# Set-up loads with waits of their own, GpSimd work at odd steps, and expert weights in 4 KB runs

### What is the reference?

```python
mod = (_silu(c) @ wmod).reshape(2, 6, 1, -1)
sa, ca, ga, sb, cb, gb = (mod[:, n] for n in range(6))
ga = (2 * (ga >= 0) - 1) * jnp.maximum(jnp.abs(ga), 0.25)      # gb likewise
h = _layernorm(x) * (1 + ca) + sa
Q, K, V = h @ Wq + bq, h @ Wk + bk, h @ Wv + bv                # reshaped to (2, 16, 4096, 16), Q and K times 1/16
A = softmax(einsum('neax,nebx->neab', Q, K), axis=2)           # over a
x = x + ga * (einsum('neab,neax->neax', A, V).reshape(...) @ Wo + bo)
h = _layernorm(x) * (1 + cb) + sb
logits = h @ Wg + bg; top 2 of 8, weights by softmax
mixed = sum over the two of w * (relu(h @ W1[e] + b1[e]) @ W2[e] + b2[e])
x = x + gb * (gamma * layernorm(mixed + h) + beta)
```

### Which lines change?

- The set-up loads are put in another order, with seven counters in place of one; Wo, Wg and the row vectors are issued by ScalarE, and wmod is loaded in two parts.
- TensorE makes the first third of the modulation for both batches, then the rest of batch 0, then block 0's turn, Q and K, then the rest of batch 1, then V. Block 0 is normalised with rows of batch 0 that are taken alone. ScalarE takes V after the rounding of q and k.
- GpSimd's first normalisation, scatter and bias go one step later; the combining of a block's expert rows starts on an odd step, its normalisation two steps later than before, and the combines stand 14 steps apart, not 13.
- W1, W2 and b1 are loaded with neighbouring rows on one partition (4 KB runs for W1 and W2), and `xs` and `w1s` are read by TensorE with strides of 2 and 4 elements.

```diff
         free = max(free, JOB_AT["Y", FIRST_JOB[g + 1] - 1] + 3, NT + TABLE_READY + 3 if g == NG - 2 else 0)
+        free += (free + 1) % 2
         at.append(free)
-        free += 13
+        free += 14
     return at
...
 COMBINE_AT = combine_tiles()
-T_END = max(COMBINE_AT[-1] + 13, JOB_AT["Y", NJ - 1] + 2)
+T_END = max(COMBINE_AT[-1] + 14, JOB_AT["Y", NJ - 1] + 2)
...
-        consts_in, bias_staged, zeros_ready, zero_filled = sem("consts_in"), sem("bias_staged"), sem("zeros_ready"), sem("zero_filled")
+        c_in, mod_first_in, mod_rest_in, proj_in = sem("c_in"), sem("mod_first_in"), sem("mod_rest_in"), sem("proj_in")
+        rest_in, expert_bias_in, first_rows = sem("rest_in"), sem("expert_bias_in"), sem("first_rows")
+        bias_staged, zeros_ready, zero_filled = sem("bias_staged"), sem("zeros_ready"), sem("zero_filled")
         x_in, x1_in = sem("x_in"), sem("x1_in")
...
         def _(sp):
-            loads = [0]
-            def cload(dst, src):
-                loads[0] += 1
-                sp.dma_start(dst, src, allow_slow_non_contiguous=True).then_inc(consts_in, 16)
+            def by_rows(src):
+                return src.rearrange("(k p) n -> p k n", p=P)
...
             sp.dma_start(xin[:, :, :], x_blocks[0]).then_inc(x_in, 16)
-            cload(wmod_s, wmod.rearrange("(k p) n -> p k n", p=P))
             for b in range(NB):
                 for k in range(2):
-                    cload(cT[:, k, b:b + 1], c[b:b + 1, k * P:(k + 1) * P].rearrange("b p -> p b"))
-            for dst, src in ((wq_s[:, :, :], Wq), (wk_s[:, :, :], Wk), (wv_s[:, :, :], Wv), (wo_s, Wo), (wg_s[:, :, :], Wg)):
-                cload(dst, src.rearrange("(k p) n -> p k n", p=P))
-            for dst, src, n in ((bo_r, bo, D), (gamma_r, gamma, D), (beta_r, beta, D), (bg_r[:, :], bg, NE)):
-                cload(dst, src.rearrange("(a n) -> a n", a=1).to_broadcast([P, n]))
+                    sp.dma_start(cT[:, k, b:b + 1], c[b:b + 1, k * P:(k + 1) * P].rearrange("b p -> p b"), allow_slow_non_contiguous=True).then_inc(c_in, 16)
+            sp.dma_start(wmod_s[:, :, 0:2 * D], by_rows(wmod)[:, :, 0:2 * D]).then_inc(mod_first_in, 16)
+            for dst, src in ((wq_s, Wq), (wk_s, Wk), (wv_s, Wv)):
+                sp.dma_start(dst[:, :, :], by_rows(src)).then_inc(proj_in, 16)
             for dst, src in ((bq_c, bq), (bk_c, bk), (bv_c, bv)):
-                cload(dst[:, :], src.rearrange("(k p) -> p k", p=P))
+                sp.dma_start(dst[:, :], src.rearrange("(k p) -> p k", p=P), allow_slow_non_contiguous=True).then_inc(proj_in, 16)
+            sp.dma_start(wmod_s[:, :, 2 * D:6 * D], by_rows(wmod)[:, :, 2 * D:6 * D]).then_inc(mod_rest_in, 16)
             for e in range(NE):
-                cload(bias_stage[:, e, 0:NF], b1[e].rearrange("(f p) -> p f", p=P))
-                cload(bias_stage[:, e, NF:NF + D], b2[e:e + 1, :].to_broadcast([P, D]))
-            assert loads[0] == CONST_LOADS, loads
+                sp.dma_start(bias_stage[:, e, 0:NF], b1[e].rearrange("(p f) -> p f", p=P), allow_slow_non_contiguous=True).then_inc(expert_bias_in, 16)
+                sp.dma_start(bias_stage[:, e, NF:NF + D], b2[e:e + 1, :].to_broadcast([P, D])).then_inc(expert_bias_in, 16)
...
                     wait_piece(sp, "U", prev)
-                sp.dma_start(w1s[k], W1[bass.ds(e, 1), :, :].rearrange("e (k p) f -> p (e k) f", p=P)).then_inc(w1_in[k], 16)
+                sp.dma_start(w1s[k], W1[bass.ds(e, 1), :, :].rearrange("e (p k) f -> p (e k) f", p=P)).then_inc(w1_in[k], 16)
                 if k == 0 and j > 1:
...
                     wait_piece(sp, "Y", prev)
-                sp.dma_start(w2s[k], W2[bass.ds(expert_reg[j], 1), :, :].rearrange("e (f p) n -> p (e f) n", p=P)).then_inc(w2_in[k], 16)
+                sp.dma_start(w2s[k], W2[bass.ds(expert_reg[j], 1), :, :].rearrange("e (p f) n -> p (e f) n", p=P)).then_inc(w2_in[k], 16)
...
-            sp.wait_ge(consts_in, 16 * CONST_LOADS)
+            sp.wait_ge(expert_bias_in, 16 * 2 * NE)
             sp.dma_start(bias_dram.rearrange("e p n -> p e n"), bias_stage).then_inc(bias_staged, 16)
...
                     for k in range(2):
-                        last = pe.transpose(bank(kind, n)[:, 0, k * P:(k + 1) * P], xs[at][:, k * P:(k + 1) * P], ident[:, :])
+                        last = pe.transpose(bank(kind, n)[:, 0, k * P:(k + 1) * P], xs[at].rearrange("r (p k) -> r k p", k=2)[:, k, :], ident[:, :])
                 else:
...
                     for k in range(2):
-                        last = pe.matmul(wide("U", n)[:, f * P:(f + 1) * P], w1s[at][:, k, f * P:(f + 1) * P], xT[at][:, k, :], start=(k == 0), stop=(k == 1))
+                        last = pe.matmul(wide("U", n)[:, f * P:(f + 1) * P], w1s[at][:, k, :].rearrange("q (p f) -> q f p", f=NF)[:, f, :], xT[at][:, k, :], start=(k == 0), stop=(k == 1))
                 if part == 1:
...
+            def modulation(b, n):
+                at = 3 * b + n
+                for k in range(2):
+                    pe.matmul(S[at // 2][:, at % 2, :], cwide[:, k, b, :], wmod_s[:, k, n * 512:(n + 1) * 512], start=(k == 0), stop=(k == 1)).then_inc(mod_ready, 1)
             pe.wait_ge(c_silu, 1)
-            for b in range(NB):
-                for n in range(3):
-                    at = 3 * b + n
-                    for k in range(2):
-                        last = pe.matmul(S[at // 2][:, at % 2, :], cwide[:, k, b, :], wmod_s[:, k, n * 512:(n + 1) * 512], start=(k == 0), stop=(k == 1))
-            last.then_inc(mod_ready, 1)
+            pe.wait_ge(mod_first_in, 16)
+            modulation(0, 0)
+            modulation(1, 0)
+            pe.wait_ge(mod_rest_in, 16)
+            modulation(0, 1)
+            modulation(0, 2)
             pe.wait_ge(consts_ready, 1)
-            for kind in PRE_PIECES:
+            pe.wait_ge(proj_in, 16 * 6)
+            for kind in ("h1T", "Q", "K"):
                 for part in range(2):
                     piece(kind, 0, part)
+            modulation(1, 1)
+            modulation(1, 2)
+            for part in range(2):
+                piece("V", 0, part)
             pe.wait_ge(rows_ready, 1)
...
-            act.wait_ge(consts_in, 16 * CONST_LOADS)
+            act.dma_start(wo_s, Wo.rearrange("(k p) n -> p k n", p=P)).then_inc(rest_in, 16)
+            act.dma_start(wg_s[:, :, :], Wg.rearrange("(k p) n -> p k n", p=P)).then_inc(rest_in, 16)
+            for dst, src, n in ((bo_r, bo, D), (gamma_r, gamma, D), (beta_r, beta, D), (bg_r[:, :], bg, NE)):
+                act.dma_start(dst, src.rearrange("(a n) -> a n", a=1).to_broadcast([P, n])).then_inc(rest_in, 16)
+            act.wait_ge(c_in, 16 * 2 * NB)
             nc.scalar.activation(csig, cT, ACT.Exp, scale=-1.0).then_inc(c_exp, 1)
-            act.wait_ge(rows_ready, 1)
-            for kind in PRE_PIECES:
-                take(kind, 0)
+            take("h1T", 0)
+            act.wait_ge(first_rows, 1)
+            take("Q", 0)
+            take("K", 0)
             round_part(0, HI)
             round_part(0, MID)
+            take("V", 0)
...
                     round_part(i + 1, MID)
-                if 1 <= i <= BLOCKS and t == 22:
+                if 1 <= i <= BLOCKS and t == 23:
                     second_weight(i - 1)
...
                 for b in range(FIRST_BLOCK[NG - 1]):
-                    if T == COMBINE_AT[b] + 10:
+                    if T == COMBINE_AT[b] + 12:
                         act.wait_ge(normed["out"], b + 1)
...
             layer_stats("one", xin, 0)
-            dve.wait_ge(mod_ready, 1)
+            dve.wait_ge(mod_ready, 2)
+            dve.tensor_copy(sa_r[:, 0, :], S[0][:, 0, 0:D])
+            dve.tensor_scalar(c1a_r[:, 0, :], S[0][:, 0, D:2 * D], 1.0, None, ALU.add)
+            dve.wait_ge(proj_in, 16 * 6)
+            dve.tensor_scalar(bq_c[:, :], bq_c[:, :], 1.0 / D, None, ALU.mult).then_inc(first_rows, 1)
+            dve.wait_ge(mod_ready, 2 * 3 * NB)
+            dve.wait_ge(rest_in, 16 * 6)
             for b in range(NB):
...
                 part = [modr[b][:, n * D:(n + 1) * D] for n in range(6)]
-                dve.tensor_copy(sa_r[:, b, :], part[0])
-                dve.tensor_scalar(c1a_r[:, b, :], part[1], 1.0, None, ALU.add)
+                if b > 0:
+                    dve.tensor_copy(sa_r[:, b, :], part[0])
+                    dve.tensor_scalar(c1a_r[:, b, :], part[1], 1.0, None, ALU.add)
                 dve.tensor_copy(sb_r[:, b, :], part[3])
...
                 link(dve.tensor_tensor(gshift_r[:, b, :], scr3[:, 1, :], beta_r, ALU.mult))
-            dve.tensor_scalar(bq_c[:, :], bq_c[:, :], 1.0 / D, None, ALU.mult).then_inc(rows_ready, 1)
+            dve.sem_inc(rows_ready, 1)
             dve.wait_ge(consts_done, 1)
...
             inverse_deviation("one", 0)
-            pool.wait_ge(rows_ready, 1)
+            pool.wait_ge(first_rows, 1)
             normalise("one", xin, xin, rows_of_batch(c1a_r, 0), rows_of_batch(sa_r, 0), 0)
             low_parts(0)
```

(12 more changed lines are left out.)

### Where does the old version spend its time?

The page is one execution under the profiler, slowest core; times in us unless marked ns, Lnnn a source line. Parts: engine busy times, 40 slices in busy tenths (PEclk is TensorE's granted clock), DMA queues, the critical chain, the costliest instruction groups (busy, mean ns, idle before and its releaser), DMA issues. The chain is left out here.

```text
span 5560.5 us, 91238 instructions
## 1 busy us (share of the span) xinstructions
PE 4935.8 (89%) x30925; PEld 1922.9 (35%) x31496; DVE 5076.3 (91%) x10206; ACT 4292.5 (77%) x3386; POOL 3558.0 (64%) x4831
## 2 busy tenths in 40 slices
PE   3888889999999999899989999989999999999954
PEld 1222223333333333333333333333333333344334
DVE  3999999999999999999999999999999999999921
ACT  1888888888878887788877888788887888878831
POOL 1566656665777666766577666776577766676543
PEclk7999999999999999999999999999999999999988
DMA  5442222344343334444324443333434433454235
GB/s 147 107 116 33 33 27 65 76 86 94 80 98 85 77 76 95 99 92 85 76 76 100 94 81 79 86 93 79 92 85 97 90 74 78 95 127 99 75 132 191
DMA packets 500531, 495.98 MB, mean 89 GB/s; under 512 B 38112, under 2 KB 411232, under 8 KB 500064
## 3 DMA queue, kind: packets, MB, share of 16 engines
q1 hardware_dynamic: 462784, 424.55, 34.5%
q0 software_dynamic: 12288, 33.57, 2.0%
q10 hardware_dynamic: 24992, 31.99, 1.7%
HBM read 363.09 MB, written 126.89 MB: 88 GB/s over the span
## 5 line engine op out<-in xcount | busy, mean ns | idle before, releaser
L866 DVE TENSOR_SCALAR_CACHE_REDUCE E<-S 128x1024 f32<-128x1024 f32 x4096 | 4804.3, 1216 | 229.3 <-PE S L714 216.1
L773 ACT ACTIVATE E<-E,row_min 128x4096 f32<-128x4096 f32 x1024 | 3799.7, 3711 | 958.5 <-DVE row_min L873 954.7
L714 PE MATMUL S<-qT,kT 128*128 128x512 bf16 x7621 | 2278.2, 385 | 285.4 <-DVE E L866 178.8
L725 PE MATMUL R<-E,wsum 128*32 128x512 f32 (+1 forms) x16384 | 1991.8, 558 | 148.2 <-POOL wsum L1090 147.6
L1086 POOL TENSOR_TENSOR rz<-zsum,minus_one 128x1 f32<-128x1 f32 x1024 | 565.6, 552 | 1426.2 <-ACT E L773 1413.6
L714 PEld LDWEIGHTS S<-qT,kT 128*128 128x128 bf16 x8192 | 598.4, 98 | 2113.0 <-DVE E L866 1494.2
L1106 POOL TENSOR_TENSOR pool_sum<-pool_sum,E 128x1024 f32<-128x1024 f32 x448 | 1071.4, 2391 | 37.3
L725 PEld LDWEIGHTS R<-E,wsum 128*32 128x32 f32 x16384 | 323.0, 108 | 1026.3 <-issue 818.1
L1104 POOL TENSOR_SCALAR E<-E,rz 128x1024 f32<-128x1024 f32 x448 | 502.4, 1122 | 0.4
L677 PEld LDWEIGHTS M<-xT,w1s 128*128 128x128 f32 x2576 | 339.0, 193 | 56.6 <-issue 11.7
L688 PE MATMUL M<-w2s,hid 128*128 128x256 f32 x1288 | 348.7, 395 | 6.3 <-ACT hT L779 6.3
(11 more groups left out here) (205 smaller groups left out, 2651.8 us busy)
## 6 DMA issues: line engine op xcount, KB each, us to landing
w1s<-in_L_ffn_W SPq DMA_DIRECT2D x161, 512.0 KB, 3.9
w2s<-in_L_ffn_W SPq DMA_DIRECT2D x161, 512.0 KB, 4.3
sorted_dram<-hid SPq DMA_DIRECT2D x12, 2816.0 KB, 24.3
qT<-q_dram SPq DMA_DIRECT2D x256, 128.0 KB
kT<-k_dram SPq DMA_DIRECT2D x256, 128.0 KB
E<-in_L_ffn_W SPq DMA_DIRECT2D x46, 512.0 KB, 4.5
bias_s<-bias_dram SPq DMA_DIRECT2D x161, 130.0 KB
xs<-sorted_dram SPq DMA_DIRECT2D x161, 128.0 KB, 2.9
```

The costliest lines, as they stand in the source:

```text
L714: last = pe.matmul(S[n % 3][:, h, :], kT[b % 2][:, tile_cols(tile)], qT[b % 2][:, q0:q0 + 512], start=True, stop=True)
L725: last = pe.matmul(R[32 * q:32 * q + 32, h, :], wsum[T % 3][:, DH * (1 - e):DH * (3 - e)], heads[:, q, e, h, :], start=(tile == 0 and e == ...
L773: nc.scalar.activation(E[T % RING][:, :], E[T % RING][:, :], ACT.Exp, bias=row_min[T % 3][:, :], scale=-1.0, accum_out=zsum[T % 3][:, :]). ...
L866: dve.tensor_scalar(E[T % RING][:, ch * CHUNK:(ch + 1) * CHUNK].rearrange("p (h n) -> p h n", h=2), S[n % 3][:, :, :], -1.0, None, ALU.mul ...
```

### How long did it take before?

| | us |
|---|---|
| median of three runs | 5563.71 (5561.94 to 5565.43) |
| profiled execution, its own time | 5562.25 |
| span of its profile | 5560.5, mean granted clock 0.976 |
| PE busy | 4935.8 (89%) |
| DVE busy | 5076.3 (91%) |
| ACT busy | 4292.5 (77%) |
| POOL busy | 3558.0 (64%) |

### What happened to the run time?

New time over old: 1.0125, so slower.

The kernel takes 5632.92 us (median of four runs, 5632.53 to 5635.01) against 5563.91 us of the kernel before in the same comparison: a ratio of 1.0125, with a 95% interval of 1.0107 to 1.0143. It is slower by 69 us, where 5425 us had been forecast. In the rows, `S` is a chunk of scores, `R` the sum of weighted rows, `wsum` GpSimd's weights for it, `w1s` the tile that holds one expert's W1 and `xs` the tile of rows for an expert; PEld is the load of a matmul's weights (its stationary operand) into TensorE.

A forecast was written before the change was run, and what follows sets the result against it. It took the set-up before the first score and VectorE in the 1,024 steady steps as bounds: 5563.7 - 44 (set-up) - 95 (GpSimd's weights) = about 5425 us, 8 in 10 between 5380 and 5485.

The forecast's parts named there:

- Set-up: Before the first score: own waits for c and wmod turn the first block 41 us earlier; with V moved, about 44 us.
- moving V behind the rounding: In the set-up: V no longer stands between K and the rounding; it ended 2.08 + 0.84 us behind K.
- GpSimd's chores at odd steps: Steady steps: lateness of GpSimd's weights mostly fits odd steps' slack; two thirds of TensorE's 147.6 us wait counted, 95 us.
- Runs of 4 KB: Loads from memory: longer runs shorten transfers that mostly end in time already; nothing counted.
- The strided read: TensorE's 2,576 weight loads, 193 ns each: if doubled, 497 us more, half on the path, near 5675 us; slower 0.05.

### Why was the prediction wrong?

The main cause of the slower time is the way in which TensorE reads `w1s`, the tile with an expert's W1, since the change: every column of the stationary operand (the weights that are loaded before a matmul) lies 16 bytes from the last. The weight load of 128 x 128 f32 went from 192 to 329 ns (medians), the matmul with it from 275 to 397 ns, 281 us in all over the 2,576 such matmuls of the steps. With only this read made contiguous again in the changed kernel it took 5409.1 us and not 5632.9; put alone into the old kernel, it made 5726.2 us of 5563.4.

Point by point:

- *Set-up, forecast 44 us.* Right. With c and the first part of wmod waited for by themselves, ScalarE began at 10.15 us, the block was normalised from 18.02 us and turned at 22.50 us (forecast 21.5, before 62.33); from the turn to the first chunk of scores it took 43.5 us and not 46.2, where 2.9 us had been forecast for moving V behind the rounding. Together the first chunk came 42.5 us earlier. With the GpSimd chores moved and the old set-up the kernel took 5449.5 us, with the new set-up 5404.9: 44.7 us.
- *GpSimd's chores at odd steps, forecast 95 us.* The mechanism was right, and one part of the gain was missing. The forecast took two thirds of the 147.6 us that TensorE waited for GpSimd's weights (that is 98 us; 95 were entered), and the two thirds were a guess, which no row gave. With these chores alone moved the waits fell to 54.8 us, by 92.8, but the kernel became 113.9 us faster. What the forecast lacked is the clock behind each long wait: TensorE's busy time in the steps fell by 36 us with the same matmuls, as the granted clock went from 0.99 to 1.00 (126 us of the steps stood at the lower level of 1.2 GHz before, and 48 us with the chores moved).
- *Runs of 4 KB (stretches that lie together in memory), counted as nothing.* Right. With the long runs of W2 and b1, but a plain read of `w1s`, the kernel took 5409.1 us, with their short runs 5410.7. With all loads and reads put back it took 5404.9, so the long runs of W1 with their read of `xs` at a stride of 2 brought nothing either.
- *The strided read, for which the sum held no term, with a chance of 0.05 for a slower kernel.* This is the step that failed. The danger was named, with the right row, but taken for unlikely without any row that showed a strided weight load. The price put beside it, a load twice as long (497 us of TensorE), half of it on the path, and 5675 us, came near in part by luck: the load grew to 1.7 times, TensorE's work by 281 us, and four fifths of that, 224 us, were on the path.

The terms that were in the sum, 44 and 95 us, were real: with the whole layout put back the kernel gained 158.5 us. The strided read then cost 224 us.

Why 281 us of work cost 224 us here and 163 us in the old kernel: part of the added work fell into time in which TensorE had idled. In the old kernel it idled 408 us in the steps, and the strided read brought this down to 322 us. Moving the chores had already taken 82 us of this idle time: the changed kernel with a plain read idled 324 us, and with the strided read 285 us. So 86 us were absorbed there and 40 us here. In both, TensorE's busy time rose by less than 281 us (by 248 and 261), since other matmuls ran a little shorter. Each half of an up projection (eight of the matmuls that read `w1s`, 1.93 us and not 1.05) held back the scores, of which VectorE can take a chunk every 1.2 us; its waits for them in the whole steps were 245 us after the change, and 64 us with the plain read.

The Trainium skill has a rule for it, in "SBUF — State Buffer", in the note on cachelines under "Door 1: The DMA port swizzle": SBUF has lines of 16 bytes, at least two hits on a line are needed for full bandwidth, and "each access that crosses to a new line pays a penalty". The trace of the `w1s` loads agrees: with f32 columns 8 bytes apart, two to a line, the load took 196 ns, and 16 bytes apart, one to a line, 329 ns. The loads for the transpose of `xs` do not fit as well: two to a line, they took 195 ns and not 141. The same note names four fp32 as the distance that is free; here a step of four elements was the one that cost, and the measurement decides. That lines are the mechanism was not isolated from other ways in which a stride of 16 bytes may differ from one of 8; shown is the price at the two strides.

### What carries over to other kernels?

A layout that makes a transfer from memory contiguous moves the stride to whoever reads the tile, and a weight load on a busy TensorE is a poor place for it: here transfers for which TensorE did not wait in the steps were shortened by 0.1 to 0.3 us each, and 224 us were paid for it. If the rows have to be paired, stop at the stride that is still cheap: pairs (8 bytes) cost 5411.3 us, fours (16 bytes) 5632.9. An access pattern that no row of the trace shows is an unpriced term: multiply its row by a plausible factor, compare that with the slack of the engine, and widen the range by it.

### What did the runs show of the hardware?

- A weight load of 128 x 128 f32 for a matmul took 192 ns with contiguous columns, 196 ns with every second element, 329 ns with every fourth.
- The load for a transpose, contiguous at 141 ns, took 195 ns at a stride of 2: the same stride that is nearly free for the f32 matmul's load costs 54 ns where the contiguous load is faster. So it is open whether the price is a step between 2 and 4 or a slope: a straight line through 195 ns at 2 and 329 ns at 4 rises by 67 ns for each element and gives 128 ns at 1, under both contiguous loads, so that a slope with a floor fits these figures too. A stride of 3, not run, would tell.
- The longer load was not hidden behind the matmul of the same size: eight matmuls of 128 columns took 1.93 us and not 1.05, so one followed the other after about (1.93 - 0.397) / 7 = 0.22 us and not after (1.05 - 0.275) / 7 = 0.11 us.
- A long wait of TensorE cost more than its length: it was followed, behind one of 3.21 us, by a stretch of 4 us with a granted clock of 0.70, a mean of both levels (1.2 and 2.4 GHz), and eight matmuls took 1.89 us that took 1.06 us a little later.
